# A strided patch convolution in three chunks of 64 rows in place of two of 96

### Which function is being tuned?

```python
x = gelu(bn(conv(x, w0, 1, 1), s0, b0))              # stem, 3 -> 12 channels
x = region_layer_dw(x, wdw, sdw, bdw, wpw, spw, bpw) # 7x7 regions: depthwise 3x3, pointwise, residual
x = gelu(x)
x = gelu(bn(conv(x, w1, 4, 0), s1, b1))              # 4x4 stride 4, 12 -> 48 channels
x = gelu(bn(conv(x, w2, 2, 0), s2, b2))
x = bn(conv(x, w3, 2, 0), s3, b3)
```

### What does the change do?

The contraction is cut into three chunks of 64 rows (4 channels by 16 taps). Columns of the two image halves, which lay side by side along the free dimension on 96 partitions, now lie on partitions 0 to 63 and 64 to 127, gathered by one transfer for each half and chunk: six in place of two for a set and batch. Each matmul uses a quarter of the array, 64 rows by 64 columns, where it used 96 rows by 64 columns. The weights are held twice, once for each half. PSUM halves and banks change roles, so the images are laid out in another order, and the token stores address them accordingly.

```diff
-        w1 = sb("w1", [96, 2, 64])
+        w1 = sb("w1", [128, 3, 64])
-        cols = sb("cols", [96, 2, 2, 2 * PER_SET, RUN])
+        cols = sb("cols", [128, 2, 3, PER_SET, RUN])
...
-                src = io["img_taps"][b].rearrange("h (r k c) (t n) -> k c t (h r) n", k=2, c=C1 // 2, t=TAPS)
-                for k in range(2):
-                    sp.dma_start(cols[:, b, k], src[k].rearrange("c t r n -> (c t) r n")).then_inc(cols_loaded[b], 16)
+                src = io["img_taps"][b].rearrange("h (r q c) (t n) -> h q c t r n", q=3, c=C1 // 3, t=TAPS)
+                for q in range(3):
+                    for h in range(2):
+                        sp.dma_start(cols[full_half(h), b, q], src[h, q].rearrange("c t r n -> (c t) r n")
+                                     ).then_inc(cols_loaded[b], 16)
...
-                rows = io["h"].rearrange("(a c f t) d -> a c f t d", a=2, c=2, t=SEQ)
+                rows = io["h"].rearrange("(c a f t) d -> a c f t d", a=2, c=2, t=SEQ)
...
-                pe.wait_ge(cols_loaded[b], 32 * (s + 1))
+                pe.wait_ge(cols_loaded[b], 96 * (s + 1))
                 out = enter("conv1", s, b)
-                for bank in range(2):
-                    for k in range(2):
-                        for side in range(2):
-                            spots = cols[:, b, k, side * PER_SET:(side + 1) * PER_SET, bank * UI * SPOTS:(bank + 1) * UI * SPOTS]
-                            mm = pe.matmul(out[full_half(side), bank, 0:PER_SET * UI * SPOTS].rearrange("p (n r e) -> p r n e", r=PER_SET, e=3),
-                                           w1[:, k, :], spots.rearrange("p r (n e) -> p r n e", e=3), start=(k == 0), stop=(k == 1))
+                for q in range(3):
+                    for h, c in QUADS:
+                        spots = cols[full_half(h), b, q, :, c * UI * SPOTS:(c + 1) * UI * SPOTS]
+                        mm = pe.matmul(out[full_half(c), h, 0:PER_SET * UI * SPOTS].rearrange("p (n r e) -> p r n e", r=PER_SET, e=3),
+                                       w1[full_half(h), q, :], spots.rearrange("p r (n e) -> p r n e", e=3), start=(q == 0), stop=(q == 2))
                 mm.then_inc(ring_filled, 1)
...
-                for bank in range(2):
-                    src = ring[:, k % 2, bank, 0:PER_SET * UI * SPOTS].rearrange("p (f y x) -> p f y x", y=3, x=3 * PER_SET)
-                    at = b * BI + bank * UI
+                for h in range(2):
+                    src = ring[:, k % 2, h, 0:PER_SET * UI * SPOTS].rearrange("p (f y x) -> p f y x", y=3, x=3 * PER_SET)
+                    at = h * BI + b * UI
```

More of the change, by code:

```diff
@@ L2230, in _layouts @@
                 j, c, odd = e // 4, e % 4 // 2, e % 2
-                image = 32 * c + UI * i + 4 * j + 2 * h + odd if i == PE_UNIT else 32 * h + UI * i + e
+                at = UI * (i % 2 * 2 + i // 2)
+                image = 32 * c + at + 4 * j + 2 * h + odd if i == PE_UNIT else 32 * h + at + e
                 img_x[:, i, h, :, e] = patches[:, :, image]
@@ L2257, in _layouts @@
     out["img_eye"] = on_lanes(np.eye(LANES, 64, dtype=f))
-    w1 = a["L0_tok_w1"].transpose(1, 2, 3, 0).reshape(2, 96, C2).transpose(1, 0, 2)
-    out["img_w1"] = np.pad(w1, ((0, 0), (0, 0), (0, 64 - C2)))
+    w1 = a["L0_tok_w1"].transpose(1, 2, 3, 0).reshape(3, 64, C2).transpose(1, 0, 2)
+    out["img_w1"] = np.tile(np.pad(w1, ((0, 0), (0, 0), (0, 64 - C2))), (2, 1, 1))
     def padded_pair(s, b):
```

### Where does the old version spend its time?

How to read it: one execution, slowest core, us unless ns; L and a number is a source line. 1 busy time by engine, 2 the same in 40 slices (tenths; PEclk the granted TensorE clock), 3 DMA queues, 4 the chain that set the end, 5 groups by cost and what they waited for, 6 DMA issues and landing times. The chain is left out here.

```text
span 2215.3 us, 41341 instructions
## 1 busy us (share of the span) xinstructions
PE 1925.1 (87%) x14658; PEld 1496.8 (68%) x14658; DVE 1082.3 (49%) x1979; ACT 930.4 (42%) x1794; POOL 407.7 (18%) x405
## 2 busy tenths in 40 slices
PE   8999989569999994689999999999997618888888
PEld 4666555324454452478888888888886618888888
DVE  6999885056666664344444444444443421111111
ACT  2565654322222220555556555656651303223222
POOL 1000000030100000012221222121221661223223
PEclk9999999879999996689999999999998559989999
DMA  5687867410000002322222222222221125342432
GB/s 136 174 205 200 212 170 186 118 47 14 7 14 6 20 1 58 107 70 62 69 66 72 66 62 67 63 68 69 70 59 41 52 71 130 82 123 46 113 82 30
DMA packets 143009, 182.91 MB, mean 83 GB/s; under 512 B 15933, under 2 KB 114369, under 8 KB 140339
## 3 DMA queue, kind: packets, MB, share of 16 engines
q1 hardware_dynamic: 127766, 167.58, 27.8%
q0 software_dynamic: 15104, 13.58, 3.9%
HBM read 172.49 MB, written 63.08 MB: 106 GB/s over the span
## 5 line engine op out<-in xcount | busy, mean ns | idle before, releaser
L1608 DVE SCALAR_TENSOR_TENSOR img_sb_acc<-img_sb_y,img_sb_par,img_sb_acc 128x3456 f32<-128x3456 f32 x80 | 305.5, 3819 | 2.8
L2062 PE MATMUL moe_ps_up_ps<-moe_sb_xT,moe_sb_up_w 96*128 96x128 f32 x1536 | 200.2, 292 | 40.3 <-DMA moe_sb_up_b<-in_up_b 39.4
L2062 PEld LDWEIGHTS moe_ps_up_ps<-moe_sb_xT,moe_sb_up_w 96*128 96x128 f32 x1536 | 194.4, 206 | 46.7 <-issue 41.5
L2109 ACT ACTIVATE moe_sb_hidden<-moe_ps_up_ps,moe_sb_up_b 128x128 f32<-128x128 f32 x384 | 113.0, 365 | 250.6 <-PE moe_ps_up_ps L2062 250.5
L730 POOL TENSOR_TENSOR att_sb_v_rows<-att_sb_v_rows,att_sb_v_b 114x768 f32<-114x768 f32 x64 | 116.7, 1823 | 510.9 <-DMA att_sb_v_rows<-v_dram 510.9
L902 ACT ACTIVATE att_sb_big<-att_ps_ring_ps,att_sb_qk_b 128x228 f32<-128x228 f32 x256 | 168.5, 693 | 93.1 <-PE att_ps_ring_ps L781 92.8
L781 PE MATMUL att_ps_ring_ps<-att_sb_xnT_high,att_sb_qkv_w_high 128*128 128x228 f32 x768 | 196.6, 280 | 0.0
L781 PE MATMUL att_ps_ring_ps<-att_sb_xnT_high,att_sb_qkv_w_low 128*128 128x228 f32 x768 | 177.5, 314 | 16.3 <-ACT att_sb_big L902 7.0
L255 PE MATMUL txt_ps_ring_ps<-txt_sb_xnT,txt_sb_in_w 96*96 96x512 f32 x384 | 179.2, 614 | 11.0 <-DVE txt_sb_conv L383 9.0
L1362 PE MATMUL img_ps_ring<-img_sb_x,img_sb_w 45*64 45x288 f32 x1920 | 148.0, 463 | 12.8 <-DMA img_sb_sb<-in_img_sb 6.5
L2036 POOL DMA_INDIRECT out_dram<-moe_sb_result,moe_sb_x x64 | 98.9, 1545 | 289.0 <-DVE moe_sb_result L2136 198.9
(11 more groups left out here) (180 smaller groups left out, 3530.3 us busy)
## 6 DMA issues: line engine op xcount, KB each, us to landing
moe_sb_down<-in_down_w SPq DMA_DIRECT2D x64, 672.0 KB
moe_sb_up_w<-in_up_w SPq DMA_DIRECT2D x64, 576.0 KB
v_dram<-att_sb_v_tok SPq DMA_DIRECT2D x96, 228.0 KB
att_sb_v_rows<-v_dram SPq DMA_DIRECT2D x64, 342.0 KB
img_taps_dram<-img_sb_taps SPq DMA_DIRECT2D x40, 540.0 KB, 7.7
img_sb_cols<-img_taps_dram SPq DMA_DIRECT2D x40, 540.0 KB, 6.3
img_sb_x<-in_img_x SPq DMA_DIRECT2D x80, 236.2 KB, 4.4
img_sb_y_swapped<-img_sb_y SPq DMA_DIRECT2D x20, 341.7 KB, 8.6
```

Source lines behind the costliest of these rows:

```text
L1608: dve.scalar_tensor_tensor(total, window(s, *ORDER[k]), tap(s, *ORDER[k]), total, ALU.mult, ALU.add).then_inc(dw_tap if k < 8 else dw_done, 1)
L2062: mm = pe.matmul(up_ps[:, (i % 2) * 2 + b, (m - b * HB) * SLOT:(m - b * HB + 1) * SLOT], up_w[:, i % 2, h, m * 128:(m + 1) * 128], xT[:, i ...
L2109: act.activation(hidden[:, i % 2, m, :], up_ps[:, (i % 2) * 2 + m // HB, (m % HB) * SLOT:(m % HB + 1) * SLOT], ACT.Gelu, bias=up_b[:, i % ...
```

### What were the times without the change?

| | before |
|---|---|
| median of 3 runs | 2215.55 us (2213.97 to 2225.15) |
| profiled execution | 2217.09 us, span 2215.3 us |
| granted TensorE clock, mean | 0.924 |
| TensorE matmul busy | 1925.1 us (87%) |
| VectorE busy | 1082.3 us (49%) |
| ScalarE busy | 930.4 us (42%) |
| stores of taps to DRAM | 40 issues of 540 KB, 7.7 us to landing |
| loads of columns from DRAM | 40 issues of 540 KB, 6.3 us to landing |

### Did it help?

Change in run time: -1.1%.

The kernel became faster by 1.1%: 2193.28 us (2190.03 to 2198.91, 6 runs) against 2217.41 us for the kernel before in the same comparison, a ratio of 0.9892 with a 95% interval of 0.987 to 0.9915.

What follows compares the result with a forecast made beforehand. The prediction took the image stage to be bound by TensorE, with VectorE close behind. 13 us saved less 7 us lost gave about 6 us faster, 2209 us against 2215.55, range 2200 to 2220 us.

Steps and rivals of the forecast that it cites:

- 7 us lost again in the image stage: Image stage: 2 us lost waiting for VectorE early, 2 us at the token store, 3 us for two tail gathers.
- The sum for the image stage: Image stage: 13 us saved on TensorE less 7 us lost, so about 6 us faster.
- The saving on TensorE: Image stage's 20 patch convolutions: each call falls from 2.57 to about 1.9 us, 0.65 us less, 13 us in all.
- VectorE's limit in the early iterations: Early image-stage iterations: VectorE has hardly any idle time, so TensorE would only wait for it; 2 us lost.
- The 5 us charged to the longer queue: SyncE's queue, image stage: six gather issues take 1.9 us more than two, costing 2 us at the token store, 3 in the tail.

### Why was the prediction wrong, and where it was right?

The prediction summed 13 us saved on TensorE and 7 us lost again in the image stage, and gave 6 us faster, 2209 us with a range of 2200 to 2220. Measured were 24 us, 2193.28 us.

**The main cause of the outcome is not the convolution but where SyncE's code lies.** The step that failed is one that the prediction left unsaid: it put the change in all other stages at nothing, because their code is unchanged. Of the 26.1 us between the two profiled executions the experts gave 17.8, the image stage 5.4. The change puts 80 more instructions into SyncE's program, and the experts' loop, much later in the same program, moves by as much. Before, SyncE stood still at each of the loop's five branches back for 2.43 to 2.97 us, with one block of 8 KB of instructions read in each stall and four more in the rest of the round; after, none was read in these rounds, and the expert stage took 371.5 us in place of 389.3. With 80 idle instructions alone put into the kernel before, its convolution untouched, the stage took 374.4 us and the kernel 2203.2 against 2214.55. With 48 idle instructions more in the changed kernel, 128 in all, the reads and the stalls came back, the stage took 389.3 us again and the kernel 2207.88. With only the data in DRAM moved, in a single run, the stage took 391.7 us.

The Trainium skill, page "Runtime: NRT & Kernel Launch", section "Instruction fetch mechanics", says that a taken branch whose target lies outside the loaded window of two pages forces a read before execution can go on. This trace agrees: one block is read in each of the five stalls of 2.43 to 2.97 us. The same section of the Trainium skill gives pages of 16 KiB, 256 instructions. Here the reads are of 8 KB, and a shift of 128 instructions brought the stalls back, so on the size the measurement decides. Only shifts of 0, 80 and 128 instructions were tried; where the loop would have to lie in general is not shown.

**The sum for the image stage came out, in part by luck.** The stage ended 5.4 us earlier (438.7 to 433.3 us) where 6 were forecast. In the two runs that left the convolution alone it ended at 442.0 and 440.0 us, in the two others with the new convolution at 433.0 and 433.2. With the loop moved back the changed kernel was 6.7 us faster than the kernel before by the medians (interval 1.8 to 8.4). But the terms of the sum were off, and their errors cancelled, as the next three paragraphs show.

**The saving on TensorE was a little under-sized.** A call went from 2.57 to 1.82 us; 0.65 us was forecast and 0.75 measured, about 15 us over 20 calls. The forecast took the 2.57 us for eight even steps of 0.32. Within the call of the kernel before pairs of weight loads start every 0.30 us (at 215.95, 216.25 and 216.55 us in one), so eight steps make 2.42 us; the other 0.15 went with the old form of the call, and six steps of 0.30 make the 1.82.

**VectorE's limit in the early iterations was right in kind and under-sized.** The prediction counted 2 us lost because VectorE has hardly any idle time there. VectorE goes without a gap up to its seventh set, so that set could start earlier only by the 2.47 us that VectorE had waited before it. It started at 222.16 us in place of 224.25: of the 6 us that eight shorter calls had saved by then, 2.1 came through and some 4 didn't. TensorE spent them waiting for columns: its waits before these eight calls grew from 2.28 to 6.03 us, while VectorE stayed busy for 39.65 of 40 us, from 100 to 140 us for one. That VectorE's pace makes those columns late is argued from these rows; no run varied it.

**The 5 us charged to the longer queue were charged to the wrong thing.** The charge was that six issues in place of two delay the token store by 2 us and the two tail gathers by 3. The wait for the token store grew by 0.3 us. With two gathers in place of six the image stage ended at the same time, 433.2 us, in a single run. What took the place of that loss is the wait for columns itself. Over the stage it grew from 12.6 to 18.9 us, and to 18.9 with two gathers as well: the convolution is ready earlier and the columns don't land correspondingly earlier. In the tail it grew by 3.9 us: it is now 8.78 before the last call but one, 8.13 in the kernel before, and 3.27 before the last call, where the kernel before had none. The timeline of the changed kernel's tail, the releaser of the idle time in brackets:

```profile
406.66 3.88 PE L1415 MATMUL img_ps_ring<-img_sb_cols,img_sb_w 64*64 64x360 f32 x24 [8.78 <-DMA img_sb_cols<-img_taps_dram]
417.63 2.05 PE L1415 MATMUL img_ps_ring<-img_sb_cols,img_sb_w 64*64 64x360 f32 x24 [3.27 <-DMA img_sb_cols<-img_taps_dram]
```

The changed kernel was 8.8 us ahead at its fourth call from the last (380.12 against 388.89 us), 7.0 at the next (391.29 against 398.32) and 5.4 at the end of the stage. The first of these drops falls where the granted clock, from 380 to 400 us, was 0.91 in place of 1.00, so at the lower of its two levels for part of the time; TensorE had been busy for 35.40 of the 40 us ahead of it, and for 36.40 in the kernel before. Why the clock fell is not shown. The second drop is in the waits of the rows above.

**What stays open.** Of the 17.5 us that five rounds lost, 13.6 are the stalls at the branch; the rest lies within the rounds and was not taken apart. From attention's last load to the start of routing it took 120.0 us in the kernel before and with the loop moved back, and 121.1 with the data moved, but 117.8 in the changed kernel and 117.7 with the longer program alone and with two gathers. So about 2.3 us more go with the position of SyncE's code; by which wait, no run here shows.

### What carries over to other kernels?

Split a difference by stages before explaining it: if a stage with unchanged code has become faster or slower, look for something that the stages share, here the length of one engine's program. When a loop that an engine's issuing paces shows a gap at its branch back that no semaphore explains, count instruction reads in a window inside the loop, and try the same kernel with idle instructions ahead of it; a gain that they give as well is not the change's own. A saving on an engine that later waits for a transfer is worth only what the transfer's landing leaves of it.

### What did the runs show of the hardware that was not expected?

A loop of SyncE read about five blocks of 8 KB of instructions in each round, one of them during a stall of 2.43 to 2.97 us at the branch back. With 80 instructions more ahead of it, it read none, and with 128 in place of these 80 it read them again. The same five rounds took 242.22 us with the reads and 224.75 without. The difference, 17.5 us, is 0.8% of this kernel, more than the 6.7 us that the change of the convolution was worth. Issuing one gather of columns as six transfers of 180 KB took 3.90 us of the queue where two took 0.94, and neither the image stage's end nor the wait for columns showed it.
